# A channel layout for the linear attention layer of a four-layer network, on one core

### What is the reference?

```python
x = x + _L0_conv_ref(_gn(x), ...)
x = x + _L1_conv_ref(_gn(x), L1_conv_w_qkv, L1_conv_w_out, L1_conv_b_out, L1_conv_ln_scale)
...
def _gn(v, G=32, eps=1e-5):      # mean and variance over all 4096 positions and 4 channels
    ...
def _L1_conv_ref(x, w_qkv, w_out, b_out, ln_scale):      # HEADS = 4, DIM_HEAD = 32, n = 4096
    qkv = jnp.einsum('bhwc,cf->bhwf', x, w_qkv)
    q, k, v = jnp.split(qkv, 3, axis=-1)
    ...
    q = jax.nn.softmax(q, axis=-1) * (1.0 / np.sqrt(DIM_HEAD))
    k = jax.nn.softmax(k, axis=1)
    v = v * (1.0 / n)
    context = jnp.einsum('bnhd,bnhe->bhde', k, v)
    out = jnp.einsum('bhde,bnhd->bnhe', context, q)
    ...
    out = jnp.einsum('bhwd,dc->bhwc', out, w_out) + b_out
    mu = jnp.mean(out, axis=-1, keepdims=True)
    var = jnp.mean(jnp.square(out - mu), axis=-1, keepdims=True)
    return (out - mu) * jax.lax.rsqrt(var + LN_EPS) * ln_scale
```

### What does the change do?

The linear attention works in another layout. Before, tokens came in with tokens on the partitions, TensorE transposed them to channels, and queries and values were computed with tokens on the partitions. Now the image is also loaded in blocks of 32x32, so that VectorE's transpose of 32x32 blocks turns it into channels; its channel block lies on the partitions of its group, and each piece of contiguous DRAM in that load is 32 elements (128 bytes). Queries and the projected output are made by channels, in matmuls of 512 columns, and turned by VectorE. The keys are multiplied with the raw tokens, and the value weights are applied to the 128x128 product. The layer norm uses a centred output weight and bias, a squared sum, and passes over the whole image. The result is stored from the block layout, in pieces of 128 bytes. `linear` has 41 slots, so the order takes 261, and what is left of it runs after the loop.

```diff
         l_tok, l_chan, l_k_c = tiles_at(0), area[:, N:2 * N], area[:, 2 * N:3 * N]
-        qv = area[:, 3 * N:5 * N].rearrange("p (t f c) -> p t f c", f=2, c=C)
-        k_t, fin = tiles_at(5 * N), tiles_at(6 * N)
+        x_blk, q_c, k_t, fin = area[:, 3 * N:4 * N], area[:, 4 * N:5 * N], tiles_at(5 * N), area[:, 6 * N:7 * N]
+        q_t, o_c, o_b = l_chan, l_k_c, area[:, 5 * N:6 * N]
...
@@ -340,12 +340,17 @@
             return [j[0:2] for j in jobs].index((kind, at)) + 1
 
 
-        lj = [("x", g, 3 + g // 3) for g in range(NG)] + [("k", g, 10 + g // 4) for g in range(NG)]
-        lj += [("qv", g, 12 + g // 3) for g in range(2 * NG)]
-        lj += [("kt", g, 17 + g // 3) for g in range(NG)]
-        lj += sorted([("qt", g, 25 + g // 3) for g in range(NG)] + [("o", g, 28 + g // 2) for g in range(NG)], key=lambda j: j[2])
+        lj = [("k", g, 6 + (g + 1) // 3) for g in range(NG)] + [("q", g, 9 + g // 2) for g in range(NG)]
+        lj += [("kt", g, 13 + g) for g in range(NG)] + [("o", g, 32 + g // 4) for g in range(NG)]
         LJ = len(lj)
-        FIRST = {kind: min(n for n, j in enumerate(lj) if j[0] == kind) for kind, _, _ in lj}
+        LOADS, STORES = 18 * 16, 4 * 16
+
+        def image_of(dram, b, g):
+            return dram[b, :, :].rearrange("(j s) c -> s j c", s=HC)[:, :, HC * g:HC * g + HC]
+
+        def evacuated(b, kind):
+            return b * LJ + after(lj, kind)
+
...
                             sp.wait_ge(l_fin, b)
+                        for g in range(GROUPS):
+                            sp.dma_start(x_blk[HC * g:HC * g + HC, :].rearrange("p (j d) -> p j d", d=HC), image_of(mid, b, g)).then_inc(l_x, 16)
+                        sp.dma_start(w_s, A["l1_w_qkv"].rearrange("c (f d) -> c f d", d=C)).then_inc(l_x, 16)
+                        sp.dma_start(wo_s, A["l1_w_out"]).then_inc(l_x, 16)
+                        sp.dma_start(bl_s, A["l1_b_out"].broadcast_to([P, C])).then_inc(l_x, 16)
+                        sp.dma_start(bcol[:, 2:3], A["l1_b_out"].rearrange("o (c u) -> (o c) u", u=1)).then_inc(l_x, 16)
+                        for g in range(GROUPS):
+                            r = slice(HC * g, HC * g + HC)
+                            sp.dma_start(ls_s[r, :], bcast(A["l1_ln_scale"][r], HC)).then_inc(l_x, 16)
+                            sp.dma_start(hm_s[r, :].rearrange("p (o d) -> p o d", d=HC),
+                                         A["ident"][0:HC, 0:HC].unsqueeze(1).broadcast_to([HC, GROUPS, HC])).then_inc(l_x, 16)
                         for r in (slice(0, P // 2), slice(P // 2, P)):
                             sp.dma_start(l_tok[r, :, :], batch(mid, b)[r, :, :]).then_inc(l_x, 16)
-                        sp.dma_start(w_s, A["l1_w_qkv"].rearrange("c (f d) -> c f d", d=C)).then_inc(l_x, 16)
-                        sp.dma_start(wo_s, A["l1_w_out"]).then_inc(l_x, 16)
-                        sp.dma_start(ls_s, bcast(A["l1_ln_scale"], P)).then_inc(l_x, 16)
-                        sp.dma_start(bl_s, A["l1_b_out"].broadcast_to([P, C])).then_inc(l_x, 16)
                     if b + 2 < BATCH and slot < 3:
                         keep(b + 2, slot + 1)
                     if slot == LG - 1:
                         sp.wait_ge(l_fin, b + 1)
-                        for r in (slice(0, P // 2), slice(P // 2, P)):
-                            sp.dma_start(batch(out, b)[r, :, :], fin[r, :, :]).then_inc(l_out, 16)
+                        for g in range(GROUPS):
+                            sp.dma_start(image_of(out, b, g), fin[HC * g:HC * g + HC, :].rearrange("p (j d) -> p j d", d=HC)).then_inc(l_out, 16)
...
             def linear(b):
...
-                                last = pe.matmul(bank[:, t * P:t * P + P], l_chan[:, i * P:i * P + P], mix, start=True, stop=True)
+                            last = pe.matmul(bank[:, :], mix, q_c[:, g * 512:g * 512 + 512], start=True, stop=True)
                         last.then_inc(l_job, 1)
+                    if 17 <= slot < 27:
+                        for t in range(tiles, tiles + (2 if slot < 21 else 4)):
+                            pe.wait_ge(l_act, b * LJ + after(lj, "kt", t // 4))
+                            mm = pe.matmul(ps_c[:, 0:P], l_tok[:, t, :], k_t[:, t, :], start=t == 0, stop=t == NT - 1)
+                            tiles += 1
+                        if tiles == NT:
+                            mm.then_inc(l_ctx, 1)
+                    if slot == 28:
+                        pe.wait_ge(l_gtc, b + 1)
+                        pe.matmul(ps_c[:, P:2 * P], lw_s[:, 2, :], l_gt, start=True, stop=True).then_inc(l_cv, 1)
+                    if slot == 30:
+                        pe.wait_ge(l_blk, b + 1)
+                        pe.matmul(ps_c[:, 2 * P:3 * P], blocks[:, :], wo_s, start=True, stop=True).then_inc(l_mix, 1)
+                    if slot == 36:
+                        pe.wait_ge(l_sq, b + 1)
+                        pe.matmul(vsum, hm_s, lsum, start=True, stop=True).then_inc(l_vs, 1)
                     yield
 
             def project(t):
@@ -675,6 +677,7 @@
                 next(side)
                 next(side)
             project(TILES - 1)
+            whole(side)
             whole(linear(BATCH - 1))
...
-                        bank = ps[n % NB][:, :]
-                        if kind in ("x", "qt"):
-                            ins = act.activation(l_chan[:, g * 512:g * 512 + 512], bank, ACT.Copy)
+                        bank, at = ps[n % NB][:, :], slice(g * 512, g * 512 + 512)
                         if kind == "k":
+                            ins = act.activation(l_k_c[:, at], bank, ACT.Copy)
+                        if kind == "q":
                             if g == 0:
...
-                        if kind in ("kt", "o"):
-                            if kind == "kt" and g == 0:
+                            ins = act.activation(q_c[:, at], bank, ACT.Identity, bias=bcol[:, 0:1])
+                        if kind == "kt":
+                            if g == 0:
                                 act.wait_ge(a_rec, RECS * min(BATCH, b + 3))
-                                act.wait_ge(l_out, b * 32)
                             ins = act.activation(k_t[:, 4 * g:4 * g + 4, :].rearrange("p t d -> p (t d)"), bank, ACT.Copy)
+                        if kind == "o":
+                            ins = act.activation(o_c[:, at], bank, ACT.Identity, bias=bcol[:, 2:3])
                         ins.then_inc(l_act, 1)
                     yield
...
@@ -957,81 +960,89 @@
...
-                q = qv[:, :, 0, :].rearrange("p t (h d) -> p t h d", d=HC)
-                per = [P, NT, 4, HC]
-                hm = hmax.rearrange("p (t h) -> p t h", h=4)
-                hs = hsum.rearrange("p (t h) -> p t h", h=4)
+                def turn(dst, src):
+                    return dve.transpose(dst.rearrange("p (j d) -> p j d", d=HC), src.rearrange("p (j d) -> p j d", d=HC))
+
+                q = q_t.rearrange("p (j d) -> p j d", d=HC)
+                per = [P, P, HC]
                 for slot in range(LG):
+                    if slot == 3:
+                        dve.wait_ge(l_x, b * LOADS + LOADS)
+                        step_l(turn(l_chan, x_blk))
+                        moments(l_chan, step_l, l_x, b * LOADS + LOADS, 0, l_stat)
+                    if slot == 5:
+                        variance(step_l, l_gsum, l_var, b)
+                    if slot == 6:
+                        scaling(step_l, l_std, l_nm, b)
+                        dve.tensor_scalar(lw_s[:, :, :], w_s[:, :, :], sc[:, 2:3], None, ALU.mult).then_inc(l_norm, 1)
                     if slot == 7:
-                        moments(l_chan, step_l, l_act, b * LJ + 1, 1, l_stat)
+                        step_l(dve.tensor_reduce(kmax[:, :], wo_s, AX, ALU.add))
...
                     if slot == 8:
-                        variance(step_l, l_gsum, l_var, b)
...
-                        dve.tensor_copy(nmean, sc[:, 3:4].broadcast_to([P, P])).then_inc(l_nm, 1)
-                        dve.tensor_scalar(lw_s[:, :, :], w_s[:, :, :], sc[:, 2:3], None, ALU.mult).then_inc(l_norm, 1)
+                        dve.wait_ge(l_bias, b + 1)
+                        dve.tensor_copy(bcol[:, 0:2], ps_s[:, 2:4]).then_inc(l_norm, 1)
                     if slot == 10:
-                        dve.wait_ge(l_bias, b + 1)
-                        dve.tensor_copy(bcol[:, :], ps_s[:, 2:3]).then_inc(l_norm, 1)
-                    if slot == 13:
-                        dve.wait_ge(l_act, b * LJ + FIRST["qv"])
+                        dve.wait_ge(l_bl, b + 1)
+                        step_l(dve.scalar_tensor_tensor(bcol[:, 2:3], ps_c[:, 3 * P:3 * P + 1], float(HC) ** -0.5 / N, bcol[:, 2:3], ALU.mult, ALU.add))
+                    if slot == 11:
+                        dve.wait_ge(l_act, evacuated(b, "k"))
                         step_l(dve.tensor_reduce(kmax[:, :], l_k_c, AX, ALU.max))
```

(110 more changed lines are left out.)

51 lines of the change are left out of this document (22 added, 29 removed).

### What did one profiled run look like?

How to read it: one execution, slowest core, us unless ns; L and a number is a source line. 1 busy time by engine, 2 the same in 40 slices (tenths; PEclk the granted TensorE clock), 3 DMA queues, 4 the chain that set the end, 5 groups by cost and what they waited for, 6 DMA issues and landing times. The chain is left out here.

```text
span 8893.7 us, 105149 instructions
## 1 busy us (share of the span) xinstructions
PE 2826.9 (32%) x40912; PEld 2118.2 (24%) x40912; DVE 5744.4 (65%) x6519; ACT 1436.4 (16%) x3359; POOL 4482.6 (50%) x4748
## 2 busy tenths in 40 slices
PE   2012000110011101110011001102554786999997
PEld 1000000000001100000011001102332665888884
DVE  7578776877666576878566665656744754555553
ACT  1000000000001000000010001002221333444442
POOL 0777777777777777777777777771000000000000
PEclk6555555555555555555555555556777898999998
DMA  4444355444633343444633343331216233222225
GB/s 83 128 116 123 108 136 144 118 121 111 167 111 112 111 127 111 121 118 118 160 111 111 109 129 111 111 107 41 49 72 186 64 99 79 67 66 67 66 66 189
DMA packets 820688, 965.84 MB, mean 109 GB/s; under 512 B 281796, under 2 KB 641336, under 8 KB 815672
## 3 DMA queue, kind: packets, MB, share of 16 engines
q0 software_dynamic: 221184, 604.27, 23.1%
q1 hardware_dynamic: 571656, 320.70, 14.7%
q10 hardware_dynamic: 27440, 34.87, 1.1%
HBM read 797.09 MB, written 155.99 MB: 107 GB/s over the span
## 5 line engine op out<-in xcount | busy, mean ns | idle before, releaser
L520 POOL DMA_INDIRECT l_rec<-records,l_row x4608 | 4426.1, 961 | 1612.6 <-issue 1403.2
L1065 DVE TENSOR_TENSOR l_rec<-l_rec,l_psv 128x4608 f32<-128x4608 f32 x128 | 634.2, 4954 | 1633.1 <-DMA l_rec<-records,l_row 1633.1
L666 PE MATMUL l_pso<-l_wo,l_att_c 128*128 128x128 f32 x256 | 101.8, 501 | 4512.4 <-DVE l_att_t L1083 4503.1
L666 PEld LDWEIGHTS l_pso<-l_wo,l_att_c 128*128 128x128 f32 x256 | 64.1, 311 | 4576.9 <-DVE l_att_t L1083 4567.2
L2339 DVE COPY l3p_mix<-l3p_ps 128x512 f32<-128x512 f32 x1024 | 659.8, 686 | 579.4 <-PE l3p_ps L2215 579.4
L1083 DVE TENSOR_REDUCE l_att_t<-l_rec 128x128 f32<-128x4608 f32 x128 | 1004.4, 7847 | 4.4
L767 ACT ACTIVATE l_prob<-l_score,l_low 128x9 f32<-128x9 f32 x512 | 148.0, 290 | 5307.7 <-DVE l_low L1069 5307.7
L2301 ACT ACTIVATE l3p_mix<-l3p_ps 128x512 f32<-128x512 f32 x1024 | 557.1, 596 | 666.6 <-PE l3p_ps L2215 666.6
L1066 DVE TENSOR_REDUCE l_psv<-l_rec 128x144 f32<-128x4608 f32 x128 | 635.0, 4961 | 4.4
L1081 DVE TENSOR_TENSOR l_rec<-l_rec,l_psv 128x4608 f32<-128x4608 f32 x128 | 634.0, 4953 | 4.5
L2176 POOL COPY l3p_four<-l3p_fil 128x128 f32 (+1 forms) x64 | 18.8, 294 | 1198.7 <-PE l3p_psm L2268 1197.6
(11 more groups left out here) (355 smaller groups left out, 5384.6 us busy)
## 6 DMA issues: line engine op xcount, KB each, us to landing
l_rec<-records,l_row POOLq DMA_INDIRECT x4608, 2.7
l2b_w<-l_w SPq DMA_DIRECT2D x32, 1024.0 KB, 10.6
records<-l_area SPq DMA_DIRECT2D x48, 512.0 KB, 9.8
l_row<-meta SPq DMA_DIRECT2D x124, 154.0 KB, 2.3
l_x_hat<-l3a_xout ACTq DMA_DIRECT2D x32, 512.0 KB, 4.7
l3p_xin<-l_x_hat SPq DMA_DIRECT2D x128, 128.0 KB, 3.1
l_y_raw<-l3p_yr SPq DMA_DIRECT2D x64, 256.0 KB, 3.4
l3p_yin<-l_y_raw SPq DMA_DIRECT2D x128, 128.0 KB, 2.9
```

Of the source, the lines that this page charges most:

```text
L520: pool.indirect_dma_start(out=rec[:, r, c % HT, :], out_offset=None, in_=records[b].rearrange("r c d -> r (c d)"), in_offset=bass.Indirect ...
L666: pe.matmul(ps_p, att_c[:, :], wo0_s[:, :], start=True, stop=True).then_inc(s_proj, 1)
L1065: step(dve.tensor_tensor(keys, keys, asked.broadcast_to([P, GROUPS, TAPS * CORNERS, HC]), ALU.mult))
```

### How long did it take before?

| | us |
|---|---|
| time, median of 3 runs (8900.43 to 8904.59) | 8904.15 |
| time of the profiled execution | 8895.49 |
| its span in the profile | 8893.7 |
| GpSimd busy, of the span | 4482.6 (50%) |
| VectorE busy | 5744.4 (65%) |
| TensorE matmul busy | 2826.9 (32%) |
| ScalarE busy | 1436.4 (16%) |
| last fetch of the main loop starts at | 6039.2 |
| first load of layer 2 is issued at | 6240.2 |
| issue time of the 2 loads of 1 MB of one linear step, after the loop | 3.75 |

### Did it help?

Run time stayed within half a per cent, up by 0.46%.

The changed kernel takes 8943.79 us (median of 8 runs, 8930.51 to 8951.92) against 8902.29 us for the kernel before (median of 8, 8894.36 to 8912.01): a ratio of 1.0046, 95% interval [1.0035, 1.0057], 41.5 us longer. On a second chip visit it was 8941.79 against 8891.80 us, ratio 1.0058 [1.0041, 1.0075]. The change makes the kernel slower, by half a per cent.

What follows compares the result with a forecast made beforehand. GpSimd's fetches set the main loop's pace, so the change acts mainly at the stage's end: 23 + 39 - 8 + 10 - 10 = +54, 8958 us. Possibly dearer small pieces raised the likeliest case to 8975 us, range 8935 to 9050.

Steps and rivals of the forecast that it cites:

- side work that spills behind the loop: After the main loop: five slots of image 2's step, six passes and short work, less two last-tile passes, +23 us.
- a longer wait for the last image's load: End of stage: image 2's store and image 3's load in one queue, 21 us per transfer, wait grows by 39 us.
- that image's work: Last image's step: fewer matmuls and evictions, no small norm instructions, three transposes, a square and a sum more, -8 us.
- the last store: Store behind the last image's last pass at the end of the stage, +10 us.
- the loop: Main loop: without VectorE's many small norm instructions GpSimd fetches faster, -10 us, net of transfers delaying fetch-row loads.
- the price of small pieces: Block loads and stores: 1.3 ns for each 128-byte piece, 21 us per transfer; possibly 2.7 ns, adding 66 us.
- small VectorE instructions slowing GpSimd: Main loop: VectorE's small norm instructions cost GpSimd fetches, 77 instead of 81 in the same 100 us.
- strongest way to end faster: Leftover slots and transfers overlap, the end costs 25 us, the loop gives back 50: 8879 us; chance of faster 0.12.

### Why was the prediction right, and where its terms were wrong?

The forecast was slower, 8975 us in a range of 8935 to 9050. Its sum had five terms: 23 us for side work that spills behind the loop, 39 for a longer wait for the last image's load, -8 for that image's work, 10 for the last store, -10 for the loop, +54 in all. The kernel came out at 8943.79 us, 41.5 longer. In the trace the same five are 23.1, 18.0, -10.0, 1.4 and -9.3, and the stage ends 23.1 us later. So the direction held for a reason that was given, the spilled work, but the largest term was sized at twice what it is, the store's at seven times, and the loop's had a wrong cause. The likeliest value was too high by 31 us. That the range held is partly luck: the result is 9 us inside its lower end, and some 14 us of it stand in no term and no trace. The 27 us by which the traces differ would have given about 8929 us, outside the range.

**The main cause is the schedule, not the new arithmetic.** The order of the side work fits 256 slots beside the loop. Two more slots per image make it 261, and the last five, with six passes over the image in them, run behind the loop, where nothing hides them and the next load waits for them. The prediction put this at +23 us. In the trace the slots fill 31.9 us there, and 8.8 us of passes had left the last tile: 23.1. Put on the kernel before alone, with empty slots, they cost 28.4 us; taken out of the changed kernel, with two stalling passes already mended, they gave back 19.0 us. The two other costs found below come out smaller in the traces, by how much earlier layer 2's first load is issued: 10.4 us for the second load of the image in the wait and 13.2 for the two mended stalls of each image, against 20 to 23 for the slots. In timed medians they are 18 and 16 us, but these are differences between chip visits, uncertain by 6 to 9 us, so that the leftover slots are the largest cost is shown by the traces and not by the times alone. The shorter last step takes 10 us off the sum.

**The step that failed most is the price of small pieces, in the terms of the wait and of the last store.** The prediction took 1.3 ns for each piece of contiguous memory, from stores in pieces of 256 bytes, so 21 us for each transfer of 16384 pieces, and thought of 2.7 ns as well, which is why it went above its own sum. That rate had been one of bytes: 8.4 MB in 42.4 us is about 200 GB/s. The store of 2 MB in pieces of 128 bytes was issued in 8.9 us, 0.5 ns a piece. With pieces of 512 bytes (and so with permuted values) the kernel took 8944.4 us against 8941.8, and in the traces of that visit the wait was 35.2 us for 40.2. The wait grew by 18.0 us, not 39, and the last store by 1.4, not 10. The Trainium skill, DMA: Bandwidth & Descriptors, Specifications, gives 512 bytes as the least transfer for the full rate; the trace agrees that smaller pieces are slower, and shows how little it was here: from 6096 to 6114 us, behind the loop, three windows of 6 us show 178, 179 and 193 GB/s with pieces of 128 bytes, and with those pieces made 512 bytes long the same windows show 194, 217 and 207. The kernel before, with pieces of 512 bytes, shows 203 to 209 GB/s in its load. Windows after, then before (last number, GB/s; the one before it, the share of the DMA engines as the view prints it):

```profile
6096.00:6102.00 6.00, 0.00 (x0) 0.00 (x0) 0.00 (x0) 0.00 (x0) 0.00 (x0) 0.50 1.42 178
...
6108.00:6114.00 6.00, 0.00 (x0) 0.00 (x0) 0.00 (x0) 0.00 (x0) 0.00 (x0) 0.50 1.23 193
```

```profile
6086.00:6090.00 4.00, 0.00 (x0) 0.00 (x0) 0.00 (x0) 0.00 (x0) 0.00 (x0) 0.50 0.87 203
...
6094.00:6098.00 4.00, 0.00 (x0) 0.00 (x0) 0.00 (x0) 0.00 (x0) 0.00 (x0) 0.50 1.20 209
```

**What the wait grew by instead is bytes, for the most part.** The image is loaded twice, in blocks and as tokens, and VectorE waited for both. With the tokens on a semaphore of their own the wait fell from 40.7 to 29.2 us in the trace, 11.5 of the 18.0 by which it had grown, and the distance to the kernel before from 50.0 to 32.0 us, a visit later. The store of the image before, which now stands right ahead of the load, added 3.2 us where the kernel before got it alone (25.9 for 22.7). The small pieces are 5.0 us of it. These three come from different traces and need not add up to the 18.0.

**The last image's step** came out close to the forecast: -8 predicted, 113.9 for 123.9 us measured. Fewer matmuls and evictions, and no 96 small norm instructions, outweigh four transposes (the forecast had counted three), a square and a sum on VectorE; the single parts of that sum were not tested.

**The term for the loop had about the right number, -10 for -9.3, by luck, and a wrong mechanism.** The prediction read a window of 100 us with 77 fetches for 81 as small VectorE instructions slowing GpSimd. It was one long fetch, 4.2 us over the usual and the only one over 0.96 us in that window, beside the bias addition, a pass over 4096 elements with both operands in SBUF. The kernel before's timeline there:

```profile
3148.64 4.41 DVE L1013 TENSOR_TENSOR l_area<-l_area,l_wq 128x4096 f32<-128x4096 f32 x1
...
3148.76 5.12 POOL L520 DMA_INDIRECT l_rec<-records,l_row  x1 [0.30 <-issue]
...
3153.09 2.03 DVE L1015 BATCH_NORM_STATS2 l_area<-l_area 128x6 f32<-128x128 f32 x10
3154.18 0.94 POOL L520 DMA_INDIRECT l_rec<-records,l_row  x1 [0.31 <-issue]
```

Beside the small norm instructions behind it a fetch takes 0.94 us again. The changed kernel has four such passes per image for two. In the loop that makes 8 long fetches for 5, or 27.5 us beyond 0.95 us each for 20.3: the new layout costs the loop 7 us here, it doesn't give any back. What brought the loop's end forward in the trace are fetches that took 946 ns for 949, 14 us in sum. With two of the four passes reading their small operand from PSUM, the kernel was 34.2 us above the kernel before instead of 50.0 (two visits), and the passes took 4.42 us as they had. The forecast's strongest way to end faster, 50 us given back where small instructions had slowed GpSimd, had nothing to stand on.

**Why fitting the order alone gave only 9.5 us.** The passes moved from behind the loop, where GpSimd was idle, to where it fetches, and two more of its fetches grew to 4.56 and 4.43 us on the way, some 7 us. That leaves 12 to 16 of the 19 to 23 us, and the 9.5 are medians of 4 and 5 times that overlap; the rest is not explained. Costs that trade against each other are measured apart only with one of them out of the way.

**What stays open.** The changed kernel's timed executions are 8 to 30 us longer than its profiled one, 21 at the median, the kernel before's 7 at the median, so the traces explain 27 of 41.5 us. In the traces the fetches ran 14 us faster in sum after the change than before it. If they did not in the timed executions, that would be the gap, but no trace of a timed execution of that visit shows it.

A part of the loss also stands in layers 2 and 3, whose code is the same. From layer 2's first load to the end it is 2653.5 us in both traces with the old layout, and 2657.2 to 2673.6 in the eight with the new one. In the longest of them the granted TensorE clock was 0.62 in a stretch of layer 2 where it was 1.00 before, and VectorE's wait there was 26.8 us for 15.9. The seven others have the 15.9 us there, and their 4 to 8 us more stand elsewhere. No run tested what sets either, nor how much of it is in the timed medians.

### What carries over to other kernels?

Where side work is cut into slots beside a loop, count the slots before adding one: a slot past the loop's end costs its full length, and what waits for it besides, however idle the engines are inside the loop. Where GpSimd issues the loop's transfers, look for fetches that grow beside VectorE passes with two operands in SBUF (here from 0.95 to 4.0 to 5.1 us, beside passes of 4.4); keep the small operand in PSUM, or run the pass where GpSimd is idle. A rate read from one transfer can be one of bytes or one of pieces, and only a row with pieces of another size tells which.

### What did the runs show that was not expected?

A fetch started beside an elementwise pass of 4096 elements with all operands in SBUF took 4.0 to 5.1 us, for 0.95 us, in every trace. This held for two different tiles, for a tile times itself (4.59 us from 3189.46, beside the square from 3188.80), and for a small operand repeated over the tile. No fetch was long beside the 32x32 transposes, the reductions, or passes of the same length with one operand in PSUM. Beside shorter passes in SBUF a fetch grew less: mostly 1.8 to 2.8 us beside passes of 1152 elements that took 2.2 us, in the preparation of layer 0. The Trainium skill, GPSIMD Engine Reference, 1. Specifications, says that GpSimd's SBUF interface is shared with VectorE, with contention from instructions with two SBUF inputs; the traces agree.

The fetches have two rates. Eight tiles without a long fetch take 360.8 to 361.1 us in the traces of the kernel before, of the one with empty slots and of the one whose order fits and nothing else, and 359.9 to 360.1 us in the traces of the changed kernel and of all others, for the same instructions on the same data; the medians are 949 and 946 ns. That is 14 us over the loop, from one trace to another, and no experiment here found what chooses between them. So a difference of less than 14 us between two traces of this kernel can be read only stretch by stretch.
